# ScalarE's order in an attention loop: the next step's exponential ahead of this step's cast

### What does this kernel compute?

```python
scores = (einsum('bshc,btc->bsht', q_lat, kv_cache) + einsum('bshr,btr->bsht', q_pe, k_pe)) * SCALE
scores = where(causal, scores, NEG_INF)
attn = softmax(scores, axis=-1)                        # 16 heads, 2048 x 2048, causal
out_lat = einsum('bsht,btc->bshc', attn, kv_cache)     # kv_cache is 64 wide
```

### Which lines change?

In each step of the loop, ScalarE's exponential of step k+1 is moved ahead of the cast of step k and of the copies of the side products of step k-1. The other engines' programs, the buffers and all semaphore counts stay as they are.

```diff
             for p in range(PAIRS):
                 for k in range(STEPS):
+                    if p * STEPS + k + 1 < PAIRS * STEPS:
+                        exponentials((k + 1) % STEPS, p * STEPS + k + 1)
                     high_probs(p, k)
                     for what, j in sides(p, k - 1) if k else []:
                         if what in LATER:
                             take_side(p, k - 1, what, j)
-                    if p * STEPS + k + 1 < PAIRS * STEPS:
-                        exponentials((k + 1) % STEPS, p * STEPS + k + 1)
                     for what, j in finishes(p, k):
                         if what == "weigh":
                             take_sums(p * UNITS + j, j % 2)
```

### What does the profiler show before the change?

One profiled execution on the slowest core, in us unless ns is written; L12 is line 12 of the kernel. 1 busy time (PEld: TensorE's weight loads), 2 busy tenths in 40 slices (PEclk: granted clock), 3 DMA queues, 4 the chain that ended last, 5 costly groups with the idle time before them and its releaser, 6 DMA issues.

```text
span 1052.9 us, 28143 instructions
## 1 busy us (share of the span) xinstructions
PE 981.0 (93%) x10846; PEld 844.9 (80%) x10846; DVE 882.3 (84%) x1667; ACT 796.3 (76%) x1222; POOL 586.7 (56%) x974
## 2 busy tenths in 40 slices
PE   4669999999999999999999999999999977999997
PEld 3458988898889888988888898889888855787775
DVE  5669998998999889989998998999899976656674
ACT  1359989999999999989998999999999954233221
POOL 4445565566566556755665566556556764456522
PEclk9789999999999999999999999999999989999998
DMA  5039999998999999999998999999999972000100
GB/s 123 0 80 193 201 182 170 219 186 170 204 195 186 177 194 203 179 187 186 211 178 184 204 191 177 177 209 191 179 190 188 189 180 69 1 21 20 41 21 21
DMA packets 594195, 159.99 MB, mean 152 GB/s; under 512 B 580881, under 2 KB 593809, under 8 KB 594065
## 3 DMA queue, kind: packets, MB, share of 16 engines
q1 hardware_dynamic: 594064, 158.23, 78.4%
HBM read 13.47 MB, written 2.10 MB: 15 GB/s over the span
## 4 chain that ended last, share of the span: by engine, by line
PE 62%; DVE 24%; POOL 5%; issue 5%; DMA 2%; ACT 1%; POOLq 0%; SPq 0%; DVEq 0%; ACTq 0%
PE scores L724 9%; PE scores L726 8%; PE scores L725 8%; DVE prob L1314 8%; DVE scores L1306 6%; PE latent L748 5%; PE shared L640 4%; PE latent L750 4%; PE latent L749 4%; PE shared L641 3%; PE shared L642 3%; PE scores L640 3%; DVE negmax L1309 3%; PE scores L641 2%; PE scores L642 2%
## 5 line engine op out<-in xcount | busy, mean ns | idle before, releaser
L1314 DVE TENSOR_TENSOR prob<-prob 128x640 f16<-128x640 f32 (+7 forms) x384 | 373.9, 974 | 0.7 <-ACT prob L984 0.7
L1035 ACT ACTIVATE prob<-scores,negmax 128x640 f32<-128x640 f32 (+7 forms) x384 | 330.8, 861 | 26.8 <-DVE negmax L1309 16.0
L984 ACT ACTIVATE prob<-prob 128x640 f16<-128x640 f32 (+7 forms) x384 | 309.8, 807 | 25.0
L724 PE MATMUL scores<-kT_hi,q_hi 128*128 128x512 f32 (+2 forms) x688 | 271.9, 395 | 3.0 <-DVE kT_lo L1251 3.0
L1306 DVE CUSTOM_DVE_ANT_0 scores<-scores,mask 128x640 f32<-128x640 f32 (+7 forms) x256 | 219.5, 858 | 49.8 <-PE scores L726 49.8
L748 PE MATMUL latent<-v_hi,probT 128*128 128x65 f16 x2176 | 243.4, 197 | 6.2 <-ACT raw_out L984 3.4
L748 PEld LDWEIGHTS latent<-v_hi,probT 128*128 128x128 f16 x2176 | 196.8, 97 | 54.6 <-issue 31.5
L726 PE MATMUL scores<-kT_hi,q_lo 128*128 128x512 f32 (+2 forms) x688 | 240.2, 349 | 0.0
L749 PE MATMUL latent<-v_lo,probT 128*128 128x64 f16 x2176 | 239.9, 192 | 0.0
L725 PE MATMUL scores<-kT_lo,q_hi 128*128 128x512 f32 (+2 forms) x688 | 239.0, 347 | 0.0
L750 PE MATMUL latent<-v_hi,probT 128*128 128x65 f16 x2176 | 238.5, 193 | 0.0
(11 more groups left out here) (189 smaller groups left out, 1817.8 us busy)
## 6 DMA issues: line engine op xcount, KB each, us to landing
probT<-prob SPq DMA_TRANSPOSE x384, 3.7
out_T<-L_attn_x SPq DMA_DIRECT2D x4, 512.0 KB, 3.9
wqn<-L_attn_wq SPq DMA_DIRECT2D x8, 256.0 KB, 3.3
wo_sb<-L_attn_wo SPq DMA_DIRECT2D x16, 128.0 KB, 3.0
x_res<-L_attn_x SPq DMA_DIRECT2D x4, 512.0 KB, 4.0
out<-result SPq DMA_DIRECT2D x8, 256.0 KB, 2.1
wqr<-L_attn_wq SPq DMA_DIRECT2D x16, 64.0 KB, 2.8
w_int<-L_ffn_wq_down SPq DMA_DIRECT2D x2, 352.0 KB, 5.0
```

The source lines that it names most:

```text
L724: pe.matmul(dst, qh, kh, start=True, stop=False)
L984: return act.activation(dst, src, ACT.Copy, **kw)
L1035: act.activation(prob[:, k % PROB_SLOTS, 0:w], scores[:, k % SCORE_SLOTS, st["first"]:st["first"] + w], ACT.Exp, bias=negmax[:, r, part:pa ...
L1314: dve.tensor_tensor(split_of(n, 1), prob[:, k % PROB_SLOTS, 0:w], split_of(n, 0), ALU.subtract)\
```

### How fast was the old version?

| | before |
|---|---|
| measured time, median of 3 runs | 1058.49 us |
| the profiled execution's own time | 1054.72 us |
| its span in the trace | 1052.9 us |
| PE busy | 981.0 us (93%) |
| VectorE (DVE) busy | 882.3 us (84%) |
| ScalarE (ACT) busy | 796.3 us (76%) |
| GpSimd (POOL) busy | 586.7 us (56%) |
| one pair of heads in the loop (561.36 - 462.19 us) | 99.2 us |

### What did the forecast say?

The prediction took VectorE, with almost no spare time, to bound the attention loop; 6.6 us per pair made 53 us in eight pairs, about 42 after PE hides a part, so 1100 us, range 1074 to 1126.

### What happened to the run time?

New time over old: 1.0716, so slower.

The changed kernel takes 1131.74 us (median, 1131.14 to 1132.68) against 1056.61 us for the kernel before in the same comparison: a ratio of 1.0716, 95% interval 1.0685 to 1.0748, or 75.1 us. It is slower, as forecast, but by far more than the 42 us that I had taken, and outside the range. The profiled execution has a span of 1129.3 us.

What follows compares the result with a forecast made beforehand.

Steps and rivals of the forecast that it cites:

- the 42 us that I had taken: Attention loop, eight pairs of heads: the loss taken from 53 us, since PE's three score slots may hide a part.
- the range: Whole kernel: 1074 to 1126 us around a predicted 1100 us; chance of slower by over 1% 0.88.
- a wide step behind a wide step, with a narrow one next: Attention loop, twice in a unit: ScalarE's exponential and cast in series delay VectorE's subtraction, about 1.7 and 1.9 us in unit 0.
- the place worked out: First unit of a pair, maximum starting at 470.97: the next wide subtraction moves from 472.73 to near 474.4, about 1.7 us later.
- the places in units 0 to 3 sum to 53 us: Wide parts of units 0 to 3: net losses of 6.6 us per pair, 53 us in eight pairs.
- units 4 to 7 lose about nothing: Units 4 to 7 of each pair: parts have nearly one size, so the late cast costs about nothing.
- only the cast had to be priced: Attention loop: the estimate counted VectorE's subtraction waiting for the late cast, and gave the side copies no time.
- The way to the other side: Attention loop: PE's matmuls are the limit, VectorE's waits fall into PE's backlog, about 1052 us; faster by over 1% 0.04.

### Why was the prediction right in direction and wrong in size?

The main cause is the late cast. ScalarE works through its program in order; with the exponential of step k+1 ahead, the cast of step k must wait until VectorE has the maximum of step k+1, and VectorE's own subtraction of step k waits for that cast. With the cast alone behind the exponential, and the side copies (ScalarE's copies of the projected queries and of turned outputs out of PSUM) ahead of both, the kernel took 1109.98 us against 1055.64: 54.3 us more, where the whole change cost 75.1. VectorE's idle time ahead of the subtractions went from 0.7 us to 69.3 us in the changed kernel.

The loop may be read as a ring: maximum, exponential, cast, subtraction, and VectorE's next maximum. VectorE's program has the subtraction of step k just ahead of the maximum of step k+3. Before, ScalarE cast step k right behind its exponential, so the maximum of step k led to that of step k+3, and the ring closed over three steps. Now the exponential of step k+1 is followed by the cast of step k, which leads to the maximum of step k+3: the ring closes over two. In ScalarE's timeline of the changed kernel an exponential ended at 503.42 us, and ScalarE then made a narrow cast, stood idle for 1.57 us for the next maximum, made that step's exponential, and did the cast of the first one only at 506.20; the same cast started 0.11 us after its exponential before the change. The Trainium skill, page "TensorE: Matmul & The Clock Gate", section "Architectural detail: the array is 16× 32×32, not 1× 128×128", says that ScalarE's and VectorE's queues are strictly first in, first out; these rows agree.

Point by point (a pair of heads has eight units of six steps; in units 0 to 3 wide steps of 6 to 8 blocks of 128 keys and narrow ones of 1 to 4 take turns):

- **That a wide step behind a wide step, with a narrow one next, is where VectorE stalls: right.** With the old order put back only in these 8 of 48 steps of a pair the kernel took 1095.75 us, 36.0 us less than the changed kernel; with the new order only there it took 1091.76 us, 35.4 us more than before. At the place worked out, in the first unit of a pair, the subtraction started 1.58 us later (forecast 1.7). The forecast's own terms, 1.21 us for the maximum, 1.12 and 1.05 us for exponential and cast and 0.2 us for handing over, give 474.55 us from the maximum's start at 470.97 and so 1.8 us later, not 474.4 and 1.7; the trace shows no handing over on top, 3.34 us for the three together.
- **That the places in units 0 to 3 sum to 53 us, of which PE's slack hides some, so 42: the term was too large.** They cost 35.4 us alone. How much PE would hide was a guess. Unit by unit 2.6, 1.85, 1.45 and 0.7 us were forecast, and the units grew by 1.69, 1.92, 0.60 and 0.58 us.
- **That units 4 to 7 lose about nothing: wrong, and the step that put the time outside the range.** They lose 4.8 us per pair (54.94 against 50.15 us), some 38 us in eight pairs. PE was busy for the whole of units 4, 5 and 6 before, so it had no slack there to hide a wait.
- **That only the cast had to be priced: wrong, and the main reason for the point before.** The change also puts the side copies behind an exponential that waits for VectorE, and PE needs its one shared bank back from these copies. With the side copies alone late the kernel took 1076.89 us against 1055.64, 21.3 us more, and units 4 to 7 grew by 2.4 us per pair; with the cast alone late they grew by 1.2 us. With the side copies put first in units 4 to 7 of the changed kernel it took 1109.82 us, 21.9 us less.
- **The way to the other side, that PE is the real limit and hides VectorE's waits: it failed.** VectorE's maxima did wait less for PE (masked ones 20.3 us in place of 49.8), but 69.3 us of new waits came in, and PE stood idle for 32.3 us ahead of the projections where it had been 8.4. Most of that follows from the late cast: it was 38.9 us with the cast alone late, and 17.6 us with the side copies alone late.

Late cast (54.3 us) and late side copies (21.3 us) make 75.6 us, beside the measured 75.1, but they do not add up as neatly as that. With the cast alone late TensorE's granted clock fell to 0.50 (1.2 of 2.4 GHz) for some 3 us in six of the eight pairs, in the pair looked at after PE had waited 1.70 us, which is about 8 of the 54.3 us (an estimate from units of 15.25 and 13.87 us with and without it); the changed kernel had this in one pair only. In a pair without it the two parts make some 8.2 us of the 9.6, and most of the rest lies in units 4 to 7 (2.4 and 1.2 us of 4.8), so some 8 to 11 us come only when both are late. A wait of PE fits that: with both late PE waited 7.8 us in seven places for the copy of projected queries ahead of one group of its matmuls (L688), and not at all there with either alone late.

What stays open: how the 21.3 us of the late side copies divide between PE's waits and slower subtractions (last section), which was not measured by a run of its own, and why the clock fell in some pairs only.

### What carries over to other kernels?

When an in-order engine sits in a ring with another one, do not ask only whether its operations come earlier; write down which step each waits for, and count over how many steps the ring closes. An operation that waits for another engine should stand behind the work whose inputs are ready. And price everything that the move carries along: here copies of 0.4 to 0.6 us, taken later out of a bank that a busy PE needs back, cost 21 us, and none of it showed in the waits of VectorE for a cast that the forecast was made of. The unevenness of the steps matters as well: with the old order put back only where a wide step follows a wide one, the waits for casts fell from 69.3 to 9.7 us. Last, before two parts of a loss are added up, look whether each run has the same clock.

### What did the runs show of the hardware?

With the side copies late, VectorE's subtractions became longer though nothing of their work had changed: 384.7 us busy in place of 373.9, and by shape the 80 of 640 columns rose from 835 to 930 ns on average, while those of 768 stayed at 1052 (1053 before). With only the cast late the sum was 373.5 us. One of the stretched subtractions, VectorE's timeline with the side copies alone late:

```profile
545.07 1.92 DVE L1314 TENSOR_TENSOR prob<-prob 128x640 f16<-128x640 f32 x1
```

and GpSimd's in the same stretch:

```profile
545.02 1.28 POOL L473 TENSOR_TENSOR w_lo<-wo_T,w_hi 128x512 fp32r<-128x512 f32 x1
546.27 0.78 POOL L490 TENSOR_TENSOR wsum<-weight,raw_out 128x4 f32<-128x4 f32 x1
```

GpSimd's operation started 0.05 us earlier and ran to 546.30; a subtraction of this width takes 0.82 us elsewhere in the same timeline, so 1.92 us is about what is left if it began to move only near the end of GpSimd's (1.23 us of waiting and 0.82 us of work would be 2.05). The Trainium skill, page "SBUF — State Buffer", section "Summary: rules for kernel authors", says that a VectorE operation with two SBUF inputs and a GpSimd operation that reads SBUF exclude each other, the second to issue waiting for the first; this row fits that.

It is not one row alone. With the side copies alone late 116 of the 384 subtractions started with more than 0.25 us of a GpSimd operation still to run, against 62 before; every one of them took longer than its width usually takes, by that rest less 0.11 to 0.15 us. Beside GpSimd's rotation of the queries, which waits for ScalarE's copy of them, the lengthening grew from 4.6 to 16.2 us, beside its splitting of the weights, as in the row shown, from 4.6 to 7.9 us. So the order of one engine (ScalarE) moved a second one's work (GpSimd's) onto a third one's (VectorE). How many of the 21.3 us this is was not measured by itself.
